# The residual sum of a routing stage moved from GpSimd to VectorE, and an earlier wait for the padding of the expert lists

## What was changed

The sum into `xab` leaves GpSimd's step and stands in VectorE's, behind the moments of `xa`. SyncE begins the padding when `pad_row` is written (the first count of `r_step`) and no longer waits for the last table.

```diff
                 @block.sync
-                    sp.wait_ge(tables, 1)
+                    sp.wait_ge(r_step, 1)
                     with sp.Fori(0, EXPERTS) as e:
                         first = sp.value_load(pad_row[0:1, bass.ds(e, 1)], min_val=0, max_val=PADROW - PADS)
                         sp.dma_start(lists[bass.ds(first, PADS), :], c_pads).then_inc(pads, 16)
...
                 @block.vector
                             moments(lambda j: xa[a][:, j, :], stat[1], mv3[a], s["stat3"], s["mv3_ready"], b)
+                        if t := at(LAG["xab"]):
+                            freed(dve, s["x_done"], t, 4)
+                            nc.vector.tensor_tensor(xab[t.slot(4)][:, :, :], xa[t.slot(2)][:, :, :], here(t), ALU.add).then_inc(s["xab_ready"], 1)
                         if t := at(LAG["x"]):
...
                 @block.gpsimd
                     def step(at):
-                        if t := at(LAG["xab"]):
-
-                            wait(pool, s["xa_ready"], t.count(1, 1), alone=True)
-                            freed(pool, s["x_done"], t, 4)
-                            nc.gpsimd.tensor_tensor(xab[t.slot(4)][:, :, :], xa[t.slot(2)][:, :, :], here(t), ALU.add).then_inc(s["xab_ready"], 1)
                         if t := at(LAG["scatter"]):
```

## The program it belongs to

```python
t = t + _L1_attn_ref(_ln_t(t), ...)     # decaying mix of tokens, then relu feed-forward
t = t + _L1_ffn_ref(_ln_t(t), ...)      # the experts

# _L1_attn_ref
x = x + attn                            # x is _ln_t(t); this sum is the tile xa below
y = _layer_norm(x, g2, beta2)
h = relu(einsum('sbd,fd->sbf', y, w1) + b1)
return x + einsum('sbf,df->sbd', h, w2) + b2

# _L1_ffn_ref
gate = softmax(xt @ Wg)
topv, topi = top_k(gate, 2)
topv = topv / (sum(topv) + 1e-06)
for e in range(8):                      # each expert on the tokens that chose it
    out += (gelu(xt @ W1[e] + b1[e]) @ W2[e] + b2[e]) * scores[:, e:e + 1]
```

## The kernel as it stood

| measure | value |
|---|---|
| time, median of 3 runs | 2090.16 us (2089.32 to 2091.12) |
| the profiled execution's own time | 2090.87 us |
| its span | 2089.1 us |
| mean granted TensorE clock in it | 0.934 of full speed |
| busy: TensorE / VectorE / ScalarE / GpSimd | 1797.3 / 1441.2 / 1249.1 / 1474.2 us |

### Profiler output for the unedited kernel

How to read it: one execution, slowest core, us unless ns; L and a number is a source line. 1 busy time by engine, 2 the same in 40 slices (tenths; PEclk the granted TensorE clock), 3 DMA queues, 4 the chain that set the end, 5 groups by cost and what they waited for, 6 DMA issues and landing times. The chain is left out here.

```text
span 2089.1 us, 55689 instructions
## 1 busy us (share of the span) xinstructions
PE 1797.3 (86%) x16591; PEld 1427.5 (68%) x16591; DVE 1441.2 (69%) x4926; ACT 1249.1 (60%) x2732; POOL 1474.2 (71%) x1756
## 2 busy tenths in 40 slices
PE   1999999999999899994999888892699999889840
PEld 1677777777777689994666666662699988778740
DVE  4677777777777679996799788884466665555520
ACT  1688888888888655552888777771345444334310
POOL 2588888888888747775177666667287778778786
PEclk7899999999999999997999999996799999999975
DMA  2000000000000000000022111123587878777743
GB/s 76 16 14 13 13 13 13 13 12 13 13 13 13 2 1 0 0 0 0 17 67 66 52 56 52 59 62 101 141 163 157 160 148 149 143 131 147 134 41 29
DMA packets 170441, 120.85 MB, mean 58 GB/s; under 512 B 29530, under 2 KB 147362, under 8 KB 170146
## 3 DMA queue, kind: packets, MB, share of 16 engines
q1 hardware_dynamic: 118524, 81.88, 14.4%
q0 software_dynamic: 49088, 35.69, 12.3%
q10 hardware_dynamic: 2678, 1.54, 0.3%
HBM read 74.79 MB, written 46.76 MB: 58 GB/s over the span
## 5 line engine op out<-in xcount | busy, mean ns | idle before, releaser
L1580 POOL DMA_INDIRECT out_dram<-c_yw,c_ids x284 | 464.4, 1635 | 154.6 <-DMA out_dram<-c_yw,c_ids 67.3
L1414 POOL DMA_INDIRECT lists<-b_listed,b_slots x256 | 251.4, 982 | 140.2 <-DVE b_slots L1284 68.8
L594 PE MATMUL bank<-vx,prob 128*64 128x144 f32 (+7 forms) x4096 | 186.3, 244 | 0.0
L1512 ACT ACTIVATE c_xT<-s_bank 128x512 f32<-128x512 f32 x71 | 42.5, 598 | 239.7 <-PE s_bank L1479 239.7
L594 PEld LDWEIGHTS bank<-vx,prob 128*64 128x64 f32 x4096 | 173.6, 137 | 16.1 <-issue 1.0
L800 POOL TENSOR_TENSOR qm<-qkT,qmask 128x256 f32<-128x256 f32 x256 | 161.2, 630 | 23.4 <-ACT qkT L688 23.4
L784 POOL TENSOR_SCALAR o_hat<-o_p,mv,rstd 128x128 f32<-128x128 f32 x128 | 101.9, 796 | 95.7 <-ACT rstd L679 95.6
L1047 PE MATMUL s_bank<-b_xT,wT 128*128 128x512 f32 x256 | 139.6, 654 | 26.4 <-ACT b_xT L1146 21.0
L764 DVE TENSOR_TENSOR prob<-s_bank,bias_tab 128x1024 f32<-128x1024 f32 x128 | 155.4, 1214 | 0.3
L654 PE MATMUL s_bank<-qm,km 64*128 64x256 f32 x1024 | 146.6, 405 | 0.0
L707 ACT ACTIVATE root<-s_bank 128x1024 bf16<-128x1024 f32 x128 | 131.1, 1024 | 18.3 <-PE s_bank L654 11.1
(11 more groups left out here) (255 smaller groups left out, 4903.5 us busy)
## 6 DMA issues: line engine op xcount, KB each, us to landing
c_rowsin<-lists SPq DMA_DIRECT2D x71, 260.0 KB, 3.1
c_w1e<-in_L_ffn_W_dram SPq DMA_DIRECT2D x71, 256.0 KB, 3.3
c_w2e<-in_L_ffn_W_dram SPq DMA_DIRECT2D x71, 256.0 KB, 3.0
c_b2e<-in_L_ffn_b_dram SPq DMA_DIRECT2D x71, 64.0 KB, 3.4
out_dram<-c_yw,c_ids POOLq DMA_INDIRECT x284
lists<-b_listed,b_slots POOLq DMA_INDIRECT x256, 2.3
x_in<-in_x_dram SPq DMA_DIRECT2D x48, 64.0 KB
out_dram<-xres SPq DMA_DIRECT2D x48, 64.0 KB
```

Source lines behind the costliest of these rows:

```text
L594: mm = nc.tensor.matmul(b_pv[NWIN * w:NWIN * w + NWIN, VB * j:8 * VB], prob[t.slot(4)][:, lo:lo + NWIN], vx[t.slot(8)][:, w, j:, :].rearra ...
L1414: pool.indirect_dma_start(lists, bass.IndirectOffsetOnAxis(ap=slots[t.slot(4)][:, 2 * j + k:2 * j + k + 1], axis=0), listed[t.slot(4)][:, ...
L1580: pool.indirect_dma_start(out, bass.IndirectOffsetOnAxis(ap=ids[t.slot(2 * YW)][:, j:j + 1], axis=0), yw[t.slot(YW)][:, j, :], None, compu ...
```

## Expected

In the routing stage TensorE was taken as busiest, VectorE close behind, so added VectorE work costs time unless offset. Savings of 1 us (exchange), 2 to 3 us (pauses) and 1 us (tail) gave 2086 us, range 2070 to 2099 us.

## Measured

Change in run time: -0.48%.

The changed kernel takes 2080.60 us (median of 12 runs, 2073.55 to 2085.33) against 2089.74 us for the kernel before in the same session: medians 9.1 us apart. The ratio, which goes by all 12 runs of each, is 0.9952, with a 95% interval of 0.9938 to 0.9966: about 7 to 13 us less. The profiled execution took 2075.60 us, at the low end of its runs.

A forecast was written before the change was run, and what follows sets the result against it.

The forecast's parts named there:

- The exchange on VectorE: Routing stage: 32 sums add 22.2 us on VectorE, stretched instructions give back 23 us (18 us in 25 steps): minus 1 us.
- The pauses behind the turns: Routing loop, where TensorE and ScalarE wait: pauses a microsecond shorter in some of five turns, saving 2 to 3 us more.
- GpSimd's last scatters: Tail of the routing stage: GpSimd begins its last 51 us of scatters about 1 us earlier, which is gained.
- The padding gains nothing: Stage's end: padding goes out 10 us earlier, but its last store was already issued before the last scatter; no gain.
- The way to slower: VectorE, routing stage: stretches ran in time it had anyway, half of the added 22 us stays: 2101 us; slower given 0.23.

## Afterwards

### Why the direction was right and one term far too small

The main cause, shown: a turn is the jump of the routing stage's loop back to its first step. Behind each of its four turns, a short VectorE instruction (the variance of the next chunk's layer norm, 128x4) on the path to ScalarE and TensorE was held up until GpSimd's residual sum had ended: it took 1.78 to 1.94 us in place of 0.17 us. Taking the sum off GpSimd removed that. With only the sum moved the kernel took 2077.98 us, with only the padding moved 2088.37 us, against 2089.07 us before; with the sum left on GpSimd and merely made to wait until that instruction and the tile behind it (`u`, the normalised chunk) were through, 2076.35 us; with the loop written out so that it has no turns, the kernels before and after took 2050.76 and 2052.41 us, and the gain was gone.

Point by point. Intervals are counted from one chunk's index list (the slots that its scatters use) to the next, one per step; of the 26 between lists 0 and 26, eight lie behind turns.

- The prediction gave 2086 us, a gain of 4 us, between 2070 and 2099 us. Measured were 2080.6 us, a gain of 9.1 us. The range held it; the gain was more than double what was forecast. Its terms were off in opposite ways, so that the time came as near as it did partly by luck.
- *The exchange on VectorE is about nil, minus 1 us.* It set 22.2 us of new sums against 23 us of stretched VectorE instructions that would shrink, averaged over all steps. The new sum was sized well (0.666 us measured, 0.694 us predicted). The 23 us were not: the 18 us read from 25 steps were scaled to 32, but the trace has no stretches outside those 25, so with its own 22.2 us the exchange was plus 4 us. Averaging was the other slip: the stretches of the variance and of u, about 12 of the 18 us, sat behind the turns, and an ordinary step lost only a part of the pick (a product of the routing tables, 128x64). So ordinary steps became longer, from 12.5 to 12.7 us, 3.0 us over the 18 intervals counted.
- *The pauses behind the turns give 2 to 3 us more.* This is the term that failed, in size. It took a microsecond in some of five turns. There are four turns, the collision came at each of them, and the eight intervals behind them shrank by 12.7 us. Of this 7.0 us is TensorE's wait at the first matmul behind the turns (18.0 us in four waits before, 11.0 us after). The other 5.7 us came later in the same intervals. There u took 2.69 to 2.86 us in place of 1.11 us behind three of the turns, held up by GpSimd's sum in the same way. And TensorE's granted clock stood at half, the lower of its two levels (1.2 in place of 2.4 GHz), for 34 us in all behind the four turns before and for 24 us after (a mean of 0.91 and 0.94 of full speed from 1160 to 1360 us); with only the padding moved it was 34 us, with only the sum moved and with the sum made to wait 14 us each. What that is worth shows in two profiles whose kernels differ only in when the padding starts: the changed kernel, with 24 us at half clock, took 121.3 us for the eight intervals, and the one with only the sum moved, with 14 us, 118.2 us. So 10 us less at half clock are worth, by estimate, about 3 of the 5.7 us. That the rest is u's stretches, 5.0 us in all, is likely but not shown.
- *GpSimd's last scatters start about 1 us earlier.* From the index list with which its unbroken run begins to its last scatter, the two profiles show 61.3 and 60.7 us: about 0.6 us, within what single profiles differ by (60.0 us both with only the padding moved and with the sum made to wait on GpSimd).
- *The padding gains nothing.* It held: alone, and some 10 us earlier, it changed the time by a factor of 0.9997 (0.9986 to 1.0007).
- *The way to slower: the stretches lay in idle time, and half of the new 22 us stays.* For ordinary steps this is partly what happened, and it shows undisguised when the turns are taken away: the routing stage was then 3.7 us longer in the profile with the sum on VectorE (464.3 against 460.6 us).

The sum from the profiles: minus 12.7 us at the turns, plus 3.0 us in ordinary steps, about minus 0.6 us in the tail, gives minus 10.3 us; the routing stage measured 10.1 us less. The expert stage behind it was 4.6 us shorter in that one profile, but in the four profiles of the kernel before, the sum moved alone, the padding moved alone and the sum made to wait it lies between 616.6 and 618.3 us with no order that follows the change; so its 4.6 us are not put down to the change, and the medians, which are 9.1 us apart, are nearer to what it is worth.

The Trainium skill, "SBUF — State Buffer", section "Who interferes with whom", says that VectorE and GpSimd share a pair of SBUF ports, that a VectorE instruction with two SBUF inputs contends with a GpSimd instruction that reads SBUF, that one in a two-port mode contends too, and that whoever issues first gets the pair and the loser blocks until the other has finished. The runs agree in what stretches and until when: the pick, the variance and u end within 0.1 us of GpSimd's sum, VectorE's own sum rose from 666 to 1396 ns on average beside an idle one on GpSimd, and a sum with one input in PSUM kept its 0.66 us. The recorded starts do not show that order: in the kernel before the variance began 0.46 to 0.64 us ahead of GpSimd's sum, and u 0.55 to 0.72 us, and both were held up all the same. Whether the variance and u, which have one SBUF tensor as input, ran in a two-port mode is shown by no row.

### What to carry to other kernels

A stretch of an instruction is priced where it falls, not as an average over the loop: list the instructions that are longer than their shortest, see at which step of the loop each lies, and follow what waits for that one. Where two engines collide, starting one of them about 2 us later with a wait (2076.35 us here) can give as much as moving the work to the other engine (2077.98 us). Before spending effort on a step of a loop, compare the intervals of its steps: here four turns cost more than anything in the steps.

### What the runs showed of the hardware

Each turn of the loop stops VectorE for 3.0 to 3.2 us with nothing that it waits for in the trace, and TensorE for 2.7 to 2.8 us in the changed kernel and 4.5 us in the kernel before. Behind every turn of these two kernels the granted clock then stood at half for some 3 to 10 us; with only the sum moved, and with the sum made to wait on GpSimd, it stayed full behind one turn of the four. Two 128x512 matmuls took 2.07 us behind some turns and 1.12 us elsewhere. Written out as one round of twenty steps, the kernel before took 2050.76 us in place of 2091.33 us, the largest effect of this study, and its steps ran evenly at 12.2 us.

The Trainium skill, "Runtime: NRT & Kernel Launch", section "Instruction fetch mechanics", says that a taken branch whose target is not in the pages at hand forces a fetch before execution goes on. The runs agree as far as they go, since the pauses vanish with the jumps, and in each of the four pauses of both kernels queue 14 of the DMA, of the kind `instruction`, moved one packet about 1 us after VectorE stopped. Such packets also come between turns, without a pause; that it is the fetch which fills the 3 us was not tested.
